# Moving one ScalarE copy ahead of the last exponentials in every second step of an attention pipeline

## The chip, the cores and the metric

The kernel runs on one core of a Trainium2 chip. The metric is the device time of one execution in microseconds (us). A core has five engines with an instruction queue each: TensorE (PE; its weight loads are listed apart as PEld), VectorE (DVE), ScalarE (ACT), GpSimd (POOL) and SyncE (SP, which here only starts DMAs). Each engine takes its instructions in the order in which the program gives them and waits for the others by semaphores.

## The reference, cut to what matters

Two layers, each a cross attention and then a mixture of experts, over x of 16 batches x 100 tokens x 256 and a context of 16 x 361 x 256:

```python
x = x + tanh(g_xattn[0]) * xattn0(layernorm(x), ctx)        # 16 heads of 16
x = x + tanh(g_ffn[0])   * moe0(layernorm(x))               # 8 experts, top 2
x = x + tanh(g_xattn[1]) * xattn1(layernorm(x), ctx)        # own keys and context keys
x = x + tanh(g_ffn[1])   * moe1(layernorm(x))               # shared expert, 15 experts, top 3, "+ x"

def xattn1(x, xa):                                          # the part that is touched
    p  = softmax(q @ k.T  * scale); pa = softmax(q @ ka.T * scale)
    out = (p @ v) * (1 - gate) + (pa @ va) * gate
    return out @ Wo + bo
def moe1(x):
    return shared_expert(x) + routed_experts(x) + x
```

The last `+ x` adds the normalised input itself (times the gate's tanh) to the residual.

## The kernel before, in words

The program has four stages: `attend0`, the first experts, `attend1`, the second experts. The change lies in `attend1`, in the program of ScalarE (`scalar`, from L1243 on).

`attend1` is a software pipeline of steps t = -1 to 19. The engines' programs are written out by hand; nothing else sets their order. In step t:

- PE computes the scores of batch t+1 by query (`by_query(t+1, u)`, L1438, four units u), from which DVE takes row maxima (`maxima`, L1100 and L1101). PE turns the maxima (`turn_max`, L1383), and DVE spreads them out (`take_max`, L1107).
- PE computes the scores of batch t by key with the maxima subtracted (`by_key(t, u)`, L1458 and L1464). ACT takes their exponentials (`exponents(t, u)`, L1286: two instructions, one for each half of the heads).
- PE sums up values with the probabilities of batch t-1 (`sum_up`, L1480), and projects keys, values and outputs (L1391, L1487). DVE normalises, mixes, and adds the output to the residual x (`residual(t-1)`, L1159).

The scores live in three pairs of PSUM banks that go round, in the order q(t+1,u), k(t,u), q(t+1,u+1), ... So unit 0 of the next batch by query, q(t+2,0), goes where k(t,3) half 0 was; the lines that make PE wait for it are

```python
            for before, half in ((n - 2, 1), (n - 1, 0)):       # scores_free, L1369 on
                if before >= 0:
                    k, at, v = score_uses[before]
                    pe.wait_ge(max_done if k == "q" else exp_done, (at * UNITS + v) * HALVES + half + 1)
```

Beside this, `attend1` prepares the second experts, one pair p of batches in every second step. For the pair p = (t-4)/2 of an even step t: DVE forms the moments, POOL a root, DVE refines it (L1815 to L1818) and writes the normalised rows `ex_xhat` (`prep.normed`, L1824, two instructions), near the end of its step. From `ex_xhat` SP starts a DMA, and ACT makes a copy scaled by the gate's tanh:

```python
    def scale_normed(act, p):
        act.wait_ge(xhat_ready, 2 * p + 2)
        need(act, base_step, 2 * (p - 1))
        act.activation(scaled_normed[p % 2][:, :, :], xhat[:, of_pair(p % XR), :], ACT.Copy, scale=tanhg[0:T, 0:1]).then_inc(sx_ready, 1)
```

(L2024 to L2027). POOL adds that copy to x (`add_normed`, L2031), and then a bias (L2034).

Of the kernel before, what the change touches and what calls it, by code (L numbers as in the profile page):

```python
# [46 lines left out]
def on(b):  # L47

    return not isinstance(b, int) or 0 <= b < B


def need(eng, sem, value):

    if not isinstance(value, int) or value > 0:
        eng.wait_ge(sem, value)
# [12 lines left out]
def pair_at(t):  # L68

    p = (t - 5) // 2  # L70
    return p if t % 2 == 1 and 0 <= p < PAIRED else None
# [836 lines left out]
def attend1(nc, m, consts, psum, xs, prep, early, fed, first, second):  # L908
# [11 lines left out]
    def key_batch(t):  # L920
        b = KEYED if t == -1 else t + NK - 1
        return b if t and b < B else None

    def x_batch(t):
        return t + 2 if 0 <= t < B - 2 else None
# [41 lines left out]
    def spread_out(t):  # L967
        return t in LIGHT or t in NO_VALUES
# [18 lines left out]
    def ring_bank(name, b):  # L987
        return ps_r[:, ring_at[name, b] % 2, :]
# [4 lines left out]
    def score_pair(kind, b, u, half):  # L993
        p = (2 * score_at[kind, b, u] + half) % PAIRS
        return ps_s[:, 2 * p:2 * p + 2, :]
# [247 lines left out]
    def scalar(act):  # L1243
        def take_key(b, i):
            name = ("key0", "key1")[i]
            act.wait_ge(ready[name], b - KEYED + 1)
            need(act, by_key_ready, (b - NK + 1) * UNITS)
            act.activation(kT[b % NK][:, i, T:KEYS], ring_bank(name, b)[:, 0:S], ACT.Identity, bias=bka[:, i:i + 1]).then_inc(taken[name], 1)

        def take_xT(b):  # L1250
            act.wait_ge(ready["xT"], b + 1)
            need(act, ready["value_own"], b - NX + 1)
            act.activation(xT[b % NX][:, :, :], ring_bank("xT", b)[:, 0:KC * T].rearrange("p (c t) -> p c t", c=KC),
                           ACT.Copy).then_inc(taken["xT"], 1)

        def take_own(b):
            act.wait_ge(ready["own"], b + 1)
            act.wait_ge(masks_set, 4)
            need(act, by_key_ready, (b - NQ + 1) * UNITS)
            bank = ring_bank("own", b)  # L1260
            for i in range(KC):
                for a in range(2):
                    act.activation(qz[b % NQ][:, i, a, :], bank[:, i * T:(i + 1) * T], ACT.Identity, bias=bqm[:, i, a:a + 1], scale=own[:, a:a + 1])
            for i in range(KC):
                last = act.activation(kT[b % NK][:, i, 0:T], bank[:, (KC + i) * T:(KC + i + 1) * T], ACT.Identity, bias=bqk[:, KC + i:KC + i + 1])
            last.then_inc(taken["own"], 1)

        def take_first_own():
            act.wait_ge(masks_set, 4)
            for i, name in enumerate(("own", "own_more")):  # L1270
                act.wait_ge(ready[name], 1)
                bank = ring_bank(name, 0)
                act.activation(kT[0][:, i, 0:T], bank[:, (KC + i) * T:(KC + i + 1) * T], ACT.Identity, bias=bqk[:, KC + i:KC + i + 1])
                for a in range(2):
                    last = act.activation(qz[0][:, i, a, :], bank[:, i * T:(i + 1) * T], ACT.Identity, bias=bqm[:, i, a:a + 1],
                                          scale=own[:, a:a + 1]).then_inc(first_own_taken, 1)
                act.wait_ge(first_own_taken, 2 * i + 2)
                act.sem_inc(taken[name], 1)

        def exponents(b, u):  # L1280
            r = TILES[u][1]
            act.wait_ge(by_key_ready, b * UNITS + u + 1)
            if u == 0:
                need(act, ready["sum_aux"], b - 1)
            for half in range(HALVES):
                act.activation(probs[b % 2][0:r, u, half * HH:(half + 1) * HH, :].rearrange("p (s h) t -> p s (h t)", s=2),  # L1286
                               score_pair("k", b, u, half)[0:r, :, 0:HS * T], ACT.Exp).then_inc(exp_done, 1)
                if u == 1 and pair_at(b) is not None:
                    prep.take_turn(act, pair_at(b), half, score_pair("k", b, 1, half))
            if u == 0 and pair_at(b - 1) is not None:  # L1290
                prep.take_logits(act, pair_at(b - 1), score_pair("k", b, 0, 1)[:, 0, :])

        def take_sum(b, i):
            name = ("sum_main", "sum_aux")[i]
            act.wait_ge(ready[name], b + 1)
            need(act, turned_ready, 2 * b + i - 1)
            act.activation(osb[i][:, :, 0:T], ring_bank(name, b)[:, 0:HG * T].rearrange("p (g t) -> p g t", t=T), ACT.Copy).then_inc(taken[name], 1)

        first.enter(act)
        act.wait_ge(w_loaded, 32)  # L1300
        fed.scalar(act, 0)
        early.scalar(act, EARLY_KEYS)
        take_xT(0)
        take_xT(1)
        take_first_own()
        fed.scalar(act, 1)
        take_own(1)
        for t in STEPS:
            if t == 4:
                second.enter(act)  # L1310
            if key_batch(t) is not None:
                take_key(key_batch(t), 0)
            if on(t):
                exponents(t, 0)
            if key_batch(t) is not None:
                take_key(key_batch(t), 1)
            if x_batch(t) is not None and t > 0:
                take_xT(x_batch(t))
            if on(t - 1):
                take_sum(t - 1, 0)  # L1320
            if on(t):
                exponents(t, 1)
            if t == 0:
                take_xT(x_batch(t))
            if on(t - 1):
                take_sum(t - 1, 1)
            if x_batch(t) is not None and not spread_out(t):
                take_own(x_batch(t))
            if B <= t <= B + 1:
                prep.early_scalar(act, range(t - B, t - B + 1))  # L1330
            if t == -1:
                fed.scalar(act, 2)
                fed.scalar(act, 3)
                second.leave(act)
            if on(t):
                exponents(t, 2)
            if x_batch(t) is not None and spread_out(t):
                take_own(x_batch(t))
            if t == 4:
                prep.scale_bias(act)  # L1340
            if on(t):
                exponents(t, 3)
            p = pair_at(t + 1)
            if p is not None and p < PAIRED - 1:
                prep.scale_normed(act, p)
            if t == B:
                prep.take_logits(act, PAIRED - 3, psum[:, 3, :])
            if t == B + 1:
                prep.take_turn(act, PAIRED - 2, 0, psum[:, 2:4, :])
                prep.take_turn(act, PAIRED - 2, 1, psum[:, 4:6, :])  # L1350
                prep.early_scalar(act, range(2, 3))
                prep.take_logits(act, PAIRED - 2, psum[:, 3, :])
                prep.early_scalar(act, range(3, 4))
            if t == B + 3:
                prep.take_turn(act, PAIRED - 1, 0, psum[:, 2:4, :])
                prep.take_turn(act, PAIRED - 1, 1, psum[:, 4:6, :])
                prep.scale_normed(act, PAIRED - 1)
                prep.early_scalar(act, range(4, 5))
                prep.take_logits(act, PAIRED - 1, psum[:, 3, :])

    def tensor(pe):
# [264 lines left out]
        pe.wait_ge(prep.logits_taken, PAIRED)  # L1626

    return Programs(sync, gpsimd, vector, scalar, tensor)


# [922 lines left out]
```

## Time and profile before

| | |
|---|---|
| median of 3 runs | 1201.78 us (1201.2 to 1202.86) |
| profiled execution | 1201.2 us, its span 1199.4 us |
| busy over the span | PE 1144.2 us (95%), DVE 624.3 (52%), ACT 475.3 (40%), POOL 391.8 (33%) |
| `attend1`'s steps | from about 555 us to 890 us; a step takes about 22 us |

Busy times of PE are modelled, so that a busy PE is not PE at its peak. "Idle before" an instruction, with the releaser behind an arrow, is time in which its engine had nothing else and waited for that releaser; "issue" is a wait for nothing that the profile shows. PEclk is the clock that TensorE was granted: 1.00 is 2.4 GHz, 0.50 is 1.2 GHz.

### The profile page before, as it was taken

Reading aid. Unit: us, or ns where it says so; the run is one execution under the profiler, and the core shown is the slowest. Engines: PE = TensorE matmul, PEld = TensorE weight load, DVE = VectorE, ACT = ScalarE, POOL = GpSimd, SP = SyncE. Lnnn points to the kernel's source line nnn. Section 1 sums busy time; section 2 is a strip of 40 time slices with the busy share of each in tenths; the row PEclk is TensorE's granted clock in tenths of the full one; section 3 lists DMA queues with packets and bytes.
Section 4 is the critical chain, followed back from the end, with each engine's and each line's share of the span. In section 5 each row is a group of like instructions: output and inputs, shape, how many; then the busy total and the mean of one; then the engine's idle time right before and its main releaser. Section 6 shows DMA issues by size and latency. Waiting matters only on the chain. (4 is left out here: it accounts for less than half of the span.)

```text
span 1199.4 us, 28945 instructions
## 1 busy us (share of the span) xinstructions
PE 1144.2 (95%) x11273; PEld 884.0 (74%) x11273; DVE 624.3 (52%) x1501; ACT 475.3 (40%) x1114; POOL 391.8 (33%) x413
## 2 busy tenths in 40 slices
PE   6999999977999999998999999999988999999998
PEld 4677777755999999985566666666655589999975
DVE  5777777776211111127887777678777412222226
ACT  3555555532333333314554454545454233333321
POOL 3676766642222222122000110110121255555410
PEclk9999999986999999999999999999999999999999
DMA  6001111403999899834012100100001379999965
GB/s 184 27 26 33 33 34 33 136 16 127 383 329 331 327 327 330 318 102 113 2 31 74 33 21 15 34 9 4 7 16 60 128 259 353 351 358 350 342 205 175
DMA packets 64391, 180.92 MB, mean 151 GB/s; under 512 B 10176, under 2 KB 36608, under 8 KB 55808
## 3 DMA queue, kind: packets, MB, share of 16 engines
q1 hardware_dynamic: 55088, 156.40, 38.3%
q0 software_dynamic: 8064, 22.03, 5.1%
q8 instruction: 91, 1.49, 0.5%
q10 hardware_dynamic: 1104, 0.64, 0.2%
q14 instruction: 44, 0.36, 0.1%
HBM read 163.11 MB, written 15.93 MB: 149 GB/s over the span
## 5 line engine op out<-in xcount | busy, mean ns | idle before, releaser
L2334 ACT ACTIVATE ex_hT<-kept_psum,ex_w 128x128 f32<-128x128 f32 x464 | 132.7, 369 | 294.8 <-PE kept_psum L2389 294.8
L2389 PE MATMUL kept_psum<-ex_xT,ex_w 128*128 128x128 f32 x1856 | 222.6, 276 | 0.0
L2296 DVE TENSOR_TENSOR ex_yt<-kept_psum,ex_b 128x256 f32<-128x256 f32 x84 | 35.7, 425 | 353.7 <-PE kept_psum L2400 353.7
L2389 PEld LDWEIGHTS kept_psum<-ex_xT,ex_w 128*128 128x128 f32 x1856 | 215.6, 193 | 0.3 <-DMA ex_w<-in_pack_in 0.2
L2400 PE MATMUL kept_psum<-ex_w,ex_hT 128*128 128x256 f32 x928 | 213.9, 379 | 0.0
L2400 PEld LDWEIGHTS kept_psum<-ex_w,ex_hT 128*128 128x128 f32 x928 | 170.1, 190 | 19.7
L2262 POOL DMA_INDIRECT ex_results<-ex_yt,ex_to_row x84 | 83.0, 988 | 254.6 <-DVE ex_yt L2296 254.6
L1286 ACT ACTIVATE at_probs<-kept_psum 120x800 f32<-120x800 f32 (+2 forms) x128 | 101.2, 841 | 97.0 <-PE kept_psum L1464 97.0
L1101 DVE TENSOR_REDUCE at_negmax<-kept_psum 100x2 f32<-100x722 f32 x128 | 115.4, 902 | 0.0
L570 ACT ACTIVATE at_probs<-kept_psum 120x800 f32<-120x800 f32 (+1 forms) x96 | 80.1, 836 | 73.3 <-PE kept_psum L693 73.2
L412 DVE TENSOR_REDUCE at_negmax<-kept_psum 120x8 bf16<-120x800 f32 (+1 forms) x96 | 90.6, 985 | 23.0 <-PE kept_psum L684 22.4
L331 POOL TENSOR_TENSOR at_sum<-at_probs 120x800 f32<-120x800 f32 (+1 forms) x47 | 76.8, 1634 | 74.7 <-ACT at_probs L570 74.5
L2255 POOL DMA_INDIRECT ex_xt<-ex_normed,ex_from_row x84 | 81.8, 974 | 50.5 <-DVE ex_from_row L1989 25.4
L1100 DVE TENSOR_REDUCE at_negmax<-kept_psum 100x2 f32<-100x200 f32 x128 | 46.4, 362 | 53.4 <-PE kept_psum L1438 52.1
L1809 POOL TENSOR_TENSOR ex_r<-ex_var,kept_mhalf 100x2 f32<-100x2 f32 x16 | 11.3, 705 | 185.6 <-DVE ex_var L1804 185.6
L1438 PE MATMUL kept_psum<-at_kT,at_qz 32*100 32x461 f32 x512 | 66.1, 585 | 3.3 <-ACT at_probs L1286 2.1
L1458 PE MATMUL kept_psum<-at_qz,at_kT 32*120 32x200 f32 (+2 forms) x1024 | 60.7, 350 | 5.2 <-DVE at_negmax L1101 4.6
L693 PE MATMUL kept_psum<-at_negmax,at_identb 120*120 120x400 bf16 (+1 forms) x192 | 50.4, 345 | 7.5 <-DVE at_negmax L412 7.5
L1458 PEld LDWEIGHTS kept_psum<-at_qz,at_kT 32*120 32x120 f32 (+2 forms) x1024 | 40.9, 173 | 20.3 <-issue 16.2
L641 PE MATMUL kept_psum<-at_ctx,at_wk 128*128 128x361 f32 x128 | 47.9, 499 | 7.6 <-DMA at_bk<-in_L_xattn_bk 6.8
L1487 PE MATMUL kept_psum<-at_wkv_aux,at_ctx 128*120 128x256 f32 (+1 forms) x192 | 48.9, 393 | 0.9 <-DVE ex_yt L2296 0.9
L659 PE MATMUL kept_psum<-at_wv,at_ctx 128*120 128x256 f32 (+1 forms) x192 | 48.3, 387 | 0.0
(256 smaller groups left out, 1674.5 us busy)
## 6 DMA issues: line engine op xcount, KB each, us to landing
ex_w<-in_pack_in SPq DMA_DIRECT2D x32, 1028.0 KB, 6.6
ex_w<-in_pack_out SPq DMA_DIRECT2D x32, 1024.0 KB, 7.7
ex_w<-in_pack_in SPq DMA_DIRECT2D x52, 514.0 KB, 5.4
ex_w<-in_pack_out SPq DMA_DIRECT2D x52, 512.0 KB, 6.1
at_ctx<-in_ctxT SPq DMA_DIRECT2D x31, 361.0 KB, 3.6
ex_normed<-ex_xhat SPq DMA_DIRECT2D x16, 200.0 KB
ex_w<-ex_results SPq DMA_DIRECT2D x6, 400.0 KB
ex_sw<-in_L_ffn_sW SPq DMA_DIRECT2D x2, 1024.0 KB
```

The lines of the kernel that those rows point to most:

```text
L331: pool.tensor_tensor(sum2[0:r, :, :], p[:, :, 0:T2], p[:, :, T2:T], ALU.add).then_inc(sum2_done, 1)
L412: dve.tensor_reduce(negmax[0:r, half, :].rearrange("p (s h) -> p s h", h=HS), by_head, AX, ALU.max, negate=True).then_inc(max_done, 1)
L570: act.activation(probs[t % 2][0:r, j, half * HH:(half + 1) * HH, :].rearrange("p (s h) t -> p s (h t)", s=2), score_pair(t, j, half)[0:r, ...
L1101: dve.tensor_reduce(by_strip[:, :, HS + u], pair[0:T, :, T:KEYS], AX, ALU.max, negate=True).then_inc(max_done, 1)
L1286: act.activation(probs[b % 2][0:r, u, half * HH:(half + 1) * HH, :].rearrange("p (s h) t -> p s (h t)", s=2), score_pair("k", b, u, half)[ ...
L1438: last = pe.matmul(score_pair("q", b, u, strip // 2)[0:T, strip % 2, 0:KEYS], qz[b % NQ][rows, i, a, :], kT[b % NK][rows, i, :], start=Tru ...
L1458: pe.matmul(score_pair("k", b, u, strip // 2)[0:r, strip % 2, i * 2 * T:(i + 1) * 2 * T], kT[b % NK][rows, i, k0:k0 + r], qz[b % NQ][rows, ...
L2255: pool.indirect_dma_start(xt[t % GATHERS][:, :], None, xhd, bass.IndirectOffsetOnAxis(from_row[:, t:t + 1], 0)).then_inc(gathered[t % GATH ...
L2262: pool.indirect_dma_start(ways, bass.IndirectOffsetOnAxis(to_row[:, t:t + 1], 0), yt[t % SCATTERS][:, :], None).then_inc(scattered[t % SCA ...
L2334: last = act.activation(hT[t % N][:, c, :], ps_h[:, (t * U + u) % N, i * P:(i + 1) * P], ACT.Gelu, bias=w1[t % N][:, B1 + c:B1 + c + 1])
L2389: last = pe.matmul(ps_h[:, (t * U + u) % N, i * P:(i + 1) * P], w1[t % N][:, c * ff + f:c * ff + f + P], xT[t % N][:, c, :], start=(c == 0 ...
L2400: last = pe.matmul(ps_y[:, t % N, 0:D], hT[t % N][:, c, :], w2[t % N][:, c * D:(c + 1) * D], start=(c == 0), stop=(c == FC - 1))
```

## The change

In ScalarE's program of `attend1`, the block with `prep.scale_normed` now stands before `exponents(t, 3)`. The semaphores and the waits of both are the same as before. The other engines' programs are word for word the same.

```diff
             if t == 4:
                 prep.scale_bias(act)
-            if on(t):
-                exponents(t, 3)
             p = pair_at(t + 1)
             if p is not None and p < PAIRED - 1:
                 prep.scale_normed(act, p)
+            if on(t):
+                exponents(t, 3)
             if t == B:
                 prep.take_logits(act, PAIRED - 3, psum[:, 3, :])
```

`pair_at(t + 1)` is a pair in the even steps 4 to 18; in steps 16 and 18 there is no `exponents`, so the order changes in six steps: 4, 6, 8, 10, 12 and 14.

ScalarE in step 4, the first of the six. `at_probs` (L1286) are the exponentials, `ex_sb` (L2022) is a bias that is scaled once, `ex_scaled_normed` (L2027) is the copy, `at_kT` (L1248) are keys that ACT takes out of PSUM in step 5:

```order
 L1286 ACTIVATE at_probs_227<-kept_psum 120x800 x2
 L2022 ACTIVATE ex_sb_221<-ex_sb_221,kept_tanhs 128x256
-L1286 ACTIVATE at_probs_227<-kept_psum 120x800 x2
 L2027 ACTIVATE ex_scaled_normed_223<-ex_xhat,kept_tanhs 100x512
+L1286 ACTIVATE at_probs_227<-kept_psum 120x800 x2
 L1248 ACTIVATE at_kT_79<-kept_psum,at_bka 128x361
 L1286 ACTIVATE at_probs_226<-kept_psum 100x800 x2
```

The two exponentials of unit 3 now stand behind the copy; what follows in step 5 stands where it stood.

ScalarE in step 14, the last of the six, where units 2 and 3 stood in a row and no keys are taken any more:

```order
 L1286 ACTIVATE at_probs_227<-kept_psum 121x800 x2
 L1297 ACTIVATE at_oa<-kept_psum 128x4x100
-L1286 ACTIVATE at_probs_227<-kept_psum 120x800 x4
+L1286 ACTIVATE at_probs_227<-kept_psum 120x800 x2
 L2027 ACTIVATE ex_scaled_normed_224<-ex_xhat,kept_tanhs 100x512
+L1286 ACTIVATE at_probs_227<-kept_psum 120x800 x2
 L1286 ACTIVATE at_probs_226<-kept_psum 100x800 x2
 L1297 ACTIVATE at_om<-kept_psum 128x4x100
```

The copy has moved from behind the fourth unit to between the third and the fourth.

## Rows read from the trace of the kernel before

**Rows 1.** Groups of the page: busy us, mean ns | idle before, releaser.

```profile
L1286 ACT ACTIVATE at_probs<-kept_psum 120x800 f32<-120x800 f32 (+2 forms) x128 | 101.2, 841 | 97.0 <-PE kept_psum L1464 97.0
```

**Rows 2.** Windows, steps 4 to 14: length, busy (x instructions) by engine, PEclk, DMA share, GB/s.

```profile
640.00:880.00 240.00, 233.60 (x3244) 152.57 (x3246) 184.89 (x434) 118.33 (x222) 27.85 (x31) 1.00 0.06 17
```

**Rows 3.** Timeline, ACT, steps 4 and 5: start, us, engine, line, [idle before <-releaser].

```profile
660.86 1.57 ACT L1286 ACTIVATE at_probs<-kept_psum 120x800 f32<-120x800 f32 x2 [3.17 <-PE kept_psum L1464]
...
663.43 0.72 ACT L2027 ACTIVATE ex_scaled_normed<-ex_xhat,kept_tanhs 100x512 f32<-100x512 f32 x1 [1.01 <-DVE ex_xhat L1824]
...
665.37 0.56 ACT L1248 ACTIVATE at_kT<-kept_psum,at_bka 128x361 f32<-128x361 f32 x1 [1.21 <-PE kept_psum L1391]
```

**Rows 4.** Timeline, PE and DVE, the same place.

```profile
661.69 0.25 PE L1383 MATMUL kept_psum<-kept_ident,at_negmax 100*128 100x100 f32 x1
661.87 1.03 PE L1438 MATMUL kept_psum<-at_kT,at_qz 32*100 32x461 f32 x8
...
662.66 0.74 DVE L1824 TENSOR_SCALAR ex_xhat<-kept_x,ex_mv,ex_rstd 100x256 f32<-100x256 f32 x2
...
663.85 1.48 PE L1391 MATMUL kept_psum<-at_ctx,at_wkv_aux 128*128 128x361 f32 x4 [0.94 <-DVE kept_x L1159]
664.19 0.36 DVE L1100 TENSOR_REDUCE at_negmax<-kept_psum 100x2 f32<-100x200 f32 x1
...
665.51 0.94 PE L1458 MATMUL kept_psum<-at_qz,at_kT 32*100 32x200 f32 x16 [0.18 <-DVE at_negmax L1101]
```

**Rows 5.** Timeline, the same place two steps on (steps 6 and 7).

```profile
705.73 1.57 ACT L1286 ACTIVATE at_probs<-kept_psum 120x800 f32<-120x800 f32 x2 [3.57 <-PE kept_psum L1464]
...
706.74 1.03 PE L1438 MATMUL kept_psum<-at_kT,at_qz 32*100 32x461 f32 x8
...
707.51 0.72 ACT L2027 ACTIVATE ex_scaled_normed<-ex_xhat,kept_tanhs 100x512 f32<-100x512 f32 x1 [0.22 <-DVE ex_xhat L1824]
...
707.92 1.48 PE L1391 MATMUL kept_psum<-at_ctx,at_wkv_aux 128*128 128x361 f32 x4 [0.15 <-DVE kept_x L1159]
708.27 0.36 DVE L1100 TENSOR_REDUCE at_negmax<-kept_psum 100x2 f32<-100x200 f32 x1
```

**Rows 6.** Timeline, step 5: a unit by query, and DVE, idle, taking its maxima.

```profile
667.96 1.03 PE L1438 MATMUL kept_psum<-at_kT,at_qz 32*100 32x461 f32 x8
...
669.06 0.37 DVE L1100 TENSOR_REDUCE at_negmax<-kept_psum 100x2 f32<-100x200 f32 x1 [2.60 <-PE kept_psum L1438]
```

**Rows 7.** Timeline, the ends of steps 12 and 14.

```profile
836.77 1.57 ACT L1286 ACTIVATE at_probs<-kept_psum 120x800 f32<-120x800 f32 x2 [1.23 <-PE kept_psum L1464]
...
838.36 0.72 ACT L2027 ACTIVATE ex_scaled_normed<-ex_xhat,kept_tanhs 100x512 f32<-100x512 f32 x1
...
876.24 1.57 ACT L1286 ACTIVATE at_probs<-kept_psum 120x800 f32<-120x800 f32 x2 [3.00 <-PE kept_psum L1464]
...
877.82 0.72 ACT L2027 ACTIVATE ex_scaled_normed<-ex_xhat,kept_tanhs 100x512 f32<-100x512 f32 x1
...
878.71 0.38 PE L1464 MATMUL kept_psum<-at_shift,at_sel 32*100 32x400 bf16 x4 [0.52 <-DVE at_shift L1107]
```

**Rows 8.** Waits, 640 to 880 us: who waited for whom, us in total, times, longest.

```profile
POOL kept_x L2031 <- ACT ex_scaled_normed L2027: 57.9, 6, 10.5
...
PE kept_psum L1438 <- ACT at_probs L1286: 1.0, 1, 1.0
```

**Rows 9.** Windows of 1 us at the end of the first attention (columns of rows 2).

```profile
252.00:253.00 1.00, 0.59 (x2) 0.27 (x2) 1.00 (x2) 0.00 (x0) 1.00 (x2) 0.58 0.00 0
258.00:259.00 1.00, 1.00 (x14) 0.60 (x7) 1.00 (x2) 0.00 (x0) 0.56 (x1) 0.51 0.00 0
269.00:270.00 1.00, 1.00 (x9) 0.76 (x8) 0.33 (x1) 0.00 (x0) 0.00 (x0) 0.61 0.00 0
```

**Rows 10.** Timeline, PE, in the same stretch.

```profile
254.63 1.70 PE L684 MATMUL kept_psum<-at_qz,at_kT 32*120 32x200 f32 x16 [0.41 <-ACT ex_xTr L1841]
...
268.39 1.25 PE L729 MATMUL kept_psum<-at_wo,at_oT 128*100 128x256 f32 x4 [2.87 <-DVE kept_x L462]
```

## The prediction

> **What bounds the kernel now.** I read the page first: PE is busy for 95% of the span, so what is asked of any edit is whether PE comes to wait. Then the windows of the touched stretch: from 640 to 880 us PE is busy for 233.6 of 240 us, at the full clock [rows 2]. ACT is busy for only 118 us there, and most of its idle time ahead of the exponentials is a wait for PE (97.0 us over the stage, [rows 1]). Taken by its share, ACT has plenty of room, and a copy of 0.72 us could stand anywhere on it. So the third view is the timeline, which tells not how busy ACT is but who waits for it, and when.
>
> In step 4 the exponentials of unit 3 start at 660.86 [rows 3]. One takes 0.84 us [rows 1], so half 0 ends at 661.70. PE starts the unit q(6,0) into those banks at 661.87 [rows 4], 0.17 us later. In step 6 it is 705.73 + 0.84 + 0.17 = 706.74, and PE starts at 706.74 [rows 5]. The same sum meets PE's start to 0.02 us at the ends of steps 8, 10, 12 and 14 too (four more of this pattern; in step 14 it is the unit by key of batch 15 that waits). The list of waits hardly shows this one (1.0 us in one instance, [rows 8]), because PE has just ended its turn of the maxima (661.69 + 0.25, [rows 4]). It is nevertheless a tight link: the exponential's first half sets PE's next start, with no slack at all.
>
> **What the change does to that link.** Nothing is added or removed; six copies trade places with six pairs of exponentials. The copy waits for `ex_xhat`, and ACT takes its instructions in order, so the exponentials now queue behind that wait. `ex_xhat` is written at 662.66 to 663.40 in step 4 [rows 4], that is 2.54 us after the exponentials could have started. No DVE instruction ahead of it needs the exponentials of unit 3, so it comes neither earlier nor later. The copy itself already started the moment `ex_xhat` was there (663.43, after 1.01 us of idling for it, [rows 3]), so it gains nothing from standing earlier. Who reads the copy is POOL alone, which has waited for it for some 10 us each time and on which nobody waits soon [rows 8]. And the ACT instruction behind the copy, the keys at 665.37, waits for PE by 1.21 us [rows 3]; taking the copy out of its way is worth nothing. Hence there is no term on the gain side.
>
> **Cost of one stall.** Two activations in a row take 1.57 us where one takes 0.84 [rows 1, 3]: they overlap by 0.11, so the exponentials start 0.72 - 0.11 = 0.61 us after the copy.
>
> - Step 4: new start 663.43 + 0.61 = 664.04, against 660.86: 3.18 us late. PE's q(6,0) moves from 661.87 to 665.05. Part of this is absorbed, since PE afterwards waited 0.94 us for DVE anyway, and DVE, busy with `ex_xhat`, the residual and the maxima's spreading, came to the maxima of q(6,0) only at 664.19 [rows 4]. An idle DVE starts them 1.10 us after the unit's start (667.96 to 669.06, [rows 6]), so now at 666.15: 1.96 us late. PE's next unit by key waits for those maxima (0.18 us of idling, [rows 4]), 1.32 us behind their start: 667.47 against 665.51, again 1.96. PE's own work between, 1.03 + 1.48 us from 665.05, ends at 667.56 by the modelled ends and is level with it.
> - Step 6: no group of roots is due on DVE, `ex_xhat` is earlier. 707.51 + 0.61 = 708.12 against 705.73: 2.39 late; q(8,0) at 709.13, its maxima at 710.23 against 708.27 [rows 5]: 1.96 late as well. Both kinds of step end at the same lateness, because the start of `ex_xhat` fixes ACT and DVE alike.
> - Steps 8 and 10 repeat 4 and 6 (3.19 and 2.39 us late at the exponentials): 1.96 each.
> - Step 12: 838.36 + 0.61 - 836.77 = 2.20 [rows 7]. PE's next work is a value projection that waited for nobody, so I take all of it.
> - Step 14: 877.82 + 0.61 - 876.24 = 2.19, less the 0.52 us for which PE then waited on DVE's `at_shift` [rows 7]: 1.67.
>
> Is it given back later in the step? From the maxima on, PE, ACT and DVE are late by the same amount, and the loop has no outside clock: the DMAs are at 6% of their engines [rows 2]. The experts behind it start from the routing of the last pair. I take nothing back. Sum of the stalls: 4 x 1.96 + 2.20 + 1.67 = 11.7 us. The bounds on this term are 0 (all absorbed by slack that I did not see) and the whole lateness of the exponentials, 2 x 3.18 + 2 x 2.39 + 2.20 + 2.19 = 15.5. The rows that carry the absorption are exact to 0.1 us, so I stay at 11.7.
>
> **The clock.** PE would now stand still from 661.94 to 665.05 in steps 4 and 8 (3.1 us) and for about 2.1 to 2.4 us in the four others. In this stretch the clock was 1.00 with no wait above about 1 us [rows 2, 8]. Elsewhere in this trace it did fall: after a wait of 2.87 us ending at 268.39, to 0.61 in the microsecond from 269 [rows 9, 10], and at 252, with 0.59 us of work in that microsecond and waits of 1.1 us around it. It came back at about 259 [rows 9], 4.4 us after dense work had begun at 254.63 [rows 10]. At half clock the unit of 16 matmuls takes 1.70 us [rows 10] where its like takes 0.94 at full clock [rows 4]. So a fall costs up to half of the 3 to 4.4 us of dense work done before the clock is back: 1.5 to 2.2 us, and I take 1.7, since part of a step is latency that doesn't scale. The bounds are 0 (it holds at every stall) and 6 x 2.2 = 13 us. The two stalls of 3.1 us are longer than the one after which it fell, the four others lie between that one and the waits at which it held; I count both of the first and two of the others: 4 x 1.7 = 6.8 us.
>
> The Trainium skill, "TensorE: Matmul & The Clock Gate", section "A second HAM failure mode: psum-queue depth-cycling", says that small idles between groups of matmuls that go round PSUM banks can be enough to make the clock swing between its two levels, and that throughput then suffers from the repeated slowing and warming. The waits of about 1 us in this attention do not bear that out (the clock is 1.00 there), the fall at 252 does. By that rule all six stalls would count, and the sum would be 6 x 1.7 = 10.2 instead of 6.8.
>
> **Sum.** The profiled execution took 1201.2 us (span 1199.4 and 1.8 around it), the median of the runs shown is 0.6 above it. 1201.2 + 11.7 + 6.8 = 1219.7; on the median, 1220.
>
> **The rivals.**
> - The stalls alone, the clock holds throughout: 1201.8 + 11.7 = 1213.5. For it: the clock never moved between 640 and 880, and PE works densely on both sides of each gap. Against it: the fall after 2.87 us.
> - The clock falls at every stall and stays down longer: 1201.8 + 11.7 + 13 = 1226.5, or 1230 with the upper bound of the stalls. For it: at 269 and at 252 the clock was down for longer than the wait that brought it down. Against it: PE there had little work. The first half of this case, a fall at every stall, is what the rule of the page above would make of the kernel.
> - No slower than before, by one mechanism: the slack of the step. PE's waits for DVE after q(t+2,0) (0.94 and 0.15 us, [rows 4, 5]) would have to swallow the lateness. That holds as long as `ex_xhat` is ready no later than about 0.3 us after the scores of unit 3; above 1 us of lateness it is slower in every row read. It is ready 1.6 to 2.5 us after. Its price would be nothing, 1201.8; the copies being off the path behind the exponentials could not make it faster, as the keys at 665.37 show.
> - The change doesn't do what it says: ACT's order is the same in effect, if `ex_xhat` were always ready. The two waits of 1.01 and 0.22 us in the order of before, already behind 1.57 us of exponentials [rows 3, 5], rule it out.
>
> **How the numbers follow.** Stalls with the clock falling at some of them: 0.60, 1216 to 1224. Stalls alone: 0.25. Falls at all of them and long: 0.12. No slower: 0.03. The range from 1212 to 1227 takes in the stalls alone with a little less lateness, and most of the third case. A measurement of this kernel can tell 0.2% (2.4 us) from no change. Slower by more than that 0.97, within it 0.02, faster 0.01.
>
> **What would show it.** In the profile of the changed kernel, each of the six copies starts after a long idle time of ACT that `ex_xhat` ends (in step 4 the 3.17 + 1.57 + 1.01 = 5.8 us of [rows 3]), and the exponentials follow it at once. The list of waits has PE L1438 (and once L1458) waiting for ACT L1286, about 3 us twice and 2 to 2.4 us otherwise. The span from the maxima of q(6,0) to those of q(8,0) grows by about 2 us, and by more if PEclk dips below 1.00 behind the stall; the experts' stage keeps its length. The prediction is wrong if PE shows no such waits, if the steps between two stalls get shorter by what the stall cost, or if the clock stays at 1.00 in all six, when the time is 1213.

## The result, and the profile after

The changed kernel takes 1220.8 us (median of 6 runs, 1218.7 to 1225.4) against 1202.7 us (median of 6, 1201.2 to 1203.8) for the kernel before: ratio 1.0155, 95% interval 1.0136 to 1.0174. It is slower by 18 us. The forecast was 1220, in a range from 1212 to 1227.

The page of the changed kernel, with the groups' columns as in [rows 1]:

```profile
span 1218.2 us, 28945 instructions
...
PE 1152.7 (95%) x11273; PEld 887.6 (73%) x11273; DVE 624.2 (51%) x1501; ACT 473.8 (39%) x1114; POOL 391.0 (32%) x413
...
L1286 ACT ACTIVATE at_probs<-kept_psum 120x800 f32<-120x800 f32 (+2 forms) x128 | 101.0, 840 | 78.6 <-PE kept_psum L1464 78.6
```

By sums alone, little speaks for 18 us. The work is the same, PE is still busy for 95%, and ACT waits for PE before its exponentials even less than before (78.6 us against 97.0 in [rows 1]), because part of that wait is now spent in front of the copy. The loss shows in the timeline and in the clock. Timeline of the changed kernel at the end of step 4, the place of [rows 3, 4]:

```profile
663.39 0.25 PE L1383 MATMUL kept_psum<-kept_ident,at_negmax 100*128 100x100 f32 x1
...
665.13 0.72 ACT L2027 ACTIVATE ex_scaled_normed<-ex_xhat,kept_tanhs 100x512 f32<-100x512 f32 x1 [5.74 <-DVE ex_xhat L1824]
...
665.76 1.54 ACT L1286 ACTIVATE at_probs<-kept_psum 120x800 f32<-120x800 f32 x2
...
666.67 1.63 PE L1438 MATMUL kept_psum<-at_kT,at_qz 32*100 32x461 f32 x8 [3.03 <-issue]
...
668.24 2.53 PE L1391 MATMUL kept_psum<-at_ctx,at_wkv_aux 128*128 128x361 f32 x4
668.35 0.37 DVE L1100 TENSOR_REDUCE at_negmax<-kept_psum 100x2 f32<-100x200 f32 x1 [2.38 <-PE kept_psum L1438]
...
670.70 0.94 PE L1458 MATMUL kept_psum<-at_qz,at_kT 32*100 32x200 f32 x16
...
670.80 0.56 ACT L1248 ACTIVATE at_kT<-kept_psum,at_bka 128x361 f32<-128x361 f32 x1 [3.50 <-PE kept_psum L1391]
```

ACT now idles for 5.74 us (the 3.17, 1.57 and 1.01 us of [rows 3] in one piece), copies, and then does the exponentials. PE, which in [rows 4] began q(6,0) 0.18 us after the start of its turn of the maxima, stands still for 3.03 us behind that turn. Behind the stall come two matmul groups that are too long: 1.63 us for q(6,0) where [rows 4] has 1.03, and 2.53 us for the keys where it has 1.48. The reason stands in the column ahead of the last two of the windows of the changed kernel (columns of [rows 2]):

```profile
665.00:666.00 1.00, 0.00 (x0) 0.00 (x0) 0.97 (x3) 0.87 (x2) 0.07 (x1) 1.00 0.08 23
666.00:667.00 1.00, 0.33 (x4) 0.29 (x8) 0.00 (x0) 1.00 (x2) 1.00 (x1) 0.99 0.73 138
667.00:668.00 1.00, 1.00 (x8) 0.00 (x0) 0.00 (x0) 0.30 (x1) 0.92 (x2) 0.50 0.99 330
...
670.00:671.00 1.00, 1.00 (x10) 0.31 (x12) 0.62 (x1) 0.20 (x1) 0.00 (x0) 0.81 0.00 0
```

PE did nothing in the microsecond from 665, worked again from 666.7, and at about 667 the clock fell to half (1.2 GHz) until about 670.4. The same dip stands behind the stalls of steps 6, 8 and 10 and not behind those of 12 and 14, as these windows of the changed kernel show:

```profile
715.00:716.00 1.00, 1.00 (x5) 0.41 (x2) 0.29 (x2) 0.00 (x0) 1.00 (x1) 0.50 0.86 315
...
763.00:764.00 1.00, 1.00 (x8) 0.01 (x2) 0.00 (x0) 0.21 (x1) 0.92 (x2) 0.50 0.95 327
...
811.00:812.00 1.00, 1.00 (x8) 0.25 (x2) 0.14 (x1) 0.00 (x0) 1.00 (x2) 0.50 0.00 0
...
856.00:857.00 1.00, 1.00 (x11) 0.51 (x4) 0.44 (x2) 0.10 (x1) 0.93 (x1) 1.00 0.04 11
...
898.00:899.00 1.00, 1.00 (x48) 0.92 (x48) 0.00 (x0) 0.81 (x2) 1.00 (x2) 1.00 0.07 16
```

The waits of PE from 640 to 900 us, to set against [rows 8]:

```profile
PE kept_psum L1438 <- issue: 12.6, 5, 3.0
PE kept_psum L1458 <- ACT at_probs L1286: 2.1, 1, 2.1
```

These are the six stalls, 14.7 us in sum (3.0 us in steps 4 and 8, 2.2 in 6 and 10, 2.0 and 2.1 in 12 and 14). For five of them the list names no releaser ("issue"); only the sixth is put down to the exponentials. A stall that the list gives to nobody is thus not one without a cause. Here its end tells it: in all six steps PE starts 0.91 to 0.96 us after the exponentials have begun (in step 4 at 666.67, after 665.76), and one of them takes 0.82 us. That is 0.1 us less than the 1.01 us of [rows 3, 4].

Where the 18 us are: the distance from one copy (L2027) to the next, in the profiled execution of each kernel. In before and after, the copy marks the moment at which `ex_xhat` is there, so the distances tell how much longer each pair of steps became.

| from the copy in step | before | after | longer by |
|---|---|---|---|
| 4 to 6 | 44.08 | 47.57 | 3.49 |
| 6 to 8 | 44.88 | 48.34 | 3.46 |
| 8 to 10 | 44.09 | 47.52 | 3.43 |
| 10 to 12 | 41.88 | 45.37 | 3.49 |
| 12 to 14 | 39.46 | 41.53 | 2.07 |
| 14 to the next | 18.55 | 19.97 | 1.42 |

Together 17.4 us. The four stalls with a dip of the clock cost 3.5 us, the two without 2.1 and 1.4. The spans of these two executions differ by 18.8 us. The one of after was already late by 1.7 us at the first copy (665.13 against 663.43), and by 2.0 us at 50 us (the first residual of the first attention, DVE L462, starts at 49.64 against 47.63), long before anything changed. From the last copy of the table to the end of the span it takes 302.8 us, against 303.0 before: what was lost stays lost, but for 0.3 us.

### The profile page after: what moved, and what is told of

It is laid out like the page before. It is cut to its first block and busy times, and to the rows that moved or that the text cites. A ratio compares the mean times of both kernels' runs of the same rounds, so it can differ in the third digit from the quotient of the medians.

```text
span 1218.2 us, 28945 instructions
## 1 busy us (share of the span) xinstructions
PE 1152.7 (95%) x11273; PEld 887.6 (73%) x11273; DVE 624.2 (51%) x1501; ACT 473.8 (39%) x1114; POOL 391.0 (32%) x413
## 5 line engine op out<-in xcount | busy, mean ns | idle before, releaser
L1286 ACT ACTIVATE at_probs<-kept_psum 120x800 f32<-120x800 f32 (+2 forms) x128 | 101.0, 840 | 78.6 <-PE kept_psum L1464 78.6
L1438 PE MATMUL kept_psum<-at_kT,at_qz 32*100 32x461 f32 x512 | 68.6, 605 | 15.8 <-issue 13.3
L684 PE MATMUL kept_psum<-at_qz,at_kT 32*120 32x200 f32 (+1 forms) x768 | 47.2, 361 | 1.4 <-ACT at_qz L561 0.7
```

The source lines that it names most:

```text
L1438: last = pe.matmul(score_pair("q", b, u, strip // 2)[0:T, strip % 2, 0:KEYS], qz[b % NQ][rows, i, a, :], kT[b % NK][rows, i, :], start=Tru ...
```

## The experiments

The theory after the result: the exponentials' half 0 releases PE, so their wait for `ex_xhat` stalls PE; each stall leaves some 2 us of lateness, and 1.5 us more if it brings the clock down. The rivals: the copy or its place costs, not the wait; the dips are harmless; the lateness is given back later. Line numbers in the kernels of the experiments can be some lines higher than here.

**Copy between the two halves.** From the changed kernel (`exponents` was given a third argument, which halves it does):

```diff
             p = pair_at(t + 1)
+            if on(t):
+                exponents(t, 3, range(1))
             if p is not None and p < PAIRED - 1:
                 prep.scale_normed(act, p)
             if on(t):
-                exponents(t, 3)
+                exponents(t, 3, range(1, HALVES))
```

> The copy of the normalised rows stands between the two halves of the exponentials of unit 3, in the same six steps; its wait for the rows and its work are those of the changed kernel. Theory (TensorE's unit q(t+2,0) waits for half 0 of these exponentials; half 1 is needed only by the unit by key that follows, at 665.51 in step 5 of the kernel before): half 0 starts as before, half 1 is ready at 664.04 + 0.84 + 0.17 = 665.05, still in time. So no stall: 1202.7 us within 0.5, TensorE's waits for the exponentials gone, clock 1.00. Rival (any place ahead of the end of unit 3 costs, since half 1 is late just the same, or the copy itself disturbs ScalarE): 1214 to 1221.

Measured: 1203.45 us against 1203.23, ratio 1.0002 (0.9987 to 1.0018). The timeline of this kernel at the end of step 4:

```profile
663.05 0.84 ACT L1286 ACTIVATE at_probs<-kept_psum 120x800 f32<-120x800 f32 x1 [3.17 <-PE kept_psum L1466]
...
664.06 1.03 PE L1440 MATMUL kept_psum<-at_kT,at_qz 32*100 32x461 f32 x8
...
665.63 0.72 ACT L2029 ACTIVATE ex_scaled_normed<-ex_xhat,kept_tanhs 100x512 f32<-100x512 f32 x1 [1.74 <-DVE ex_xhat L1826]
...
666.26 0.82 ACT L1286 ACTIVATE at_probs<-kept_psum 120x800 f32<-120x800 f32 x1
...
667.70 0.94 PE L1460 MATMUL kept_psum<-at_qz,at_kT 32*100 32x200 f32 x16 [0.18 <-DVE at_negmax L1101]
```

ACT waits for the rows all the same (1.74 us), and half 1 is 2.5 us later than right behind half 0. But half 0 is not late, PE starts q(6,0) 0.17 us behind it, and half 1 ends at 667.08, 0.6 us before the unit by key that needs it. With 0.2 us between the medians, and 2.2 us at most by the interval, the whole cost of the change hangs on one of the two halves.

**The copy ahead of both halves, of rows that are ready.** From the kernel before. In steps 6 to 14 the copy takes the place that it has in the changed kernel, but copies the rows of the pair before; step 4 keeps its old order (the conditions for this are not shown). The kernel thus leaves out that the right rows are copied:

```diff
-                prep.scale_normed(act, p)
+                prep.scale_normed(act, p, 1)      # 1: rows and wait of pair p - 1
...
-            need(dve, sx_ready, p - XR + 1)
+            need(dve, sx_ready, p - XR + 2)
...
+        pool.wait_ge(xhat_ready, 2 * p + 2)       # in add_normed
```

> The copy stands ahead of both exponentials of unit 3 as in the changed kernel, in the five steps 6 to 14, but copies the rows of the pair before, which have been ready for two steps (in step 4 the order is that of the kernel before); GpSimd waits for the new rows by itself. It leaves out that the right rows are copied. Theory (the wait for the rows costs, not the copy or its place): ScalarE does the copy in the time in which it waits for TensorE anyway (3.0 to 3.6 us in steps 6, 8, 10 and 14, 1.2 us in step 12), so 1202.7 us within 0.5 and no dip of the clock. Rival (the 0.61 us of copy ahead of the exponentials costs by itself): up to 5 x 0.6 = 3 us more, 1205.7.

Measured: 1203.1 us against 1203.23, ratio 1.0000 (0.9985 to 1.0014). ACT in step 8 of this kernel:

```profile
748.49 0.77 ACT L2029 ACTIVATE ex_scaled_normed<-ex_xhat,kept_tanhs 100x512 f32<-100x512 f32 x1
...
752.21 1.56 ACT L1286 ACTIVATE at_probs<-kept_psum 120x800 f32<-120x800 f32 x2 [2.96 <-PE kept_psum L1466]
```

The copy stands in what was the wait for PE, of which 2.96 us are left. The place and the work are free to within 1.7 us, so the 3 us of the rival are excluded; the wait costs. The clock did dip once in this stretch, which is taken up at the end.

**Filling the stalls.** In the changed kernel, matmuls whose result is overwritten, behind `turn_max(t)` (the kernel has such matmuls at other places already, L1376 to L1378):

```diff
+        FILLED = {5: 18, 7: 13, 9: 18, 11: 13}
...
                 turn_max(t)
+            if t in FILLED:
+                for _ in range(FILLED[t]):
+                    pe.matmul(score_pair("q", t + 1, 0, 0)[:, 0, 0:P], ident[:, :], wa[:, 0, 0:P], start=True, stop=True)
```

> The changed kernel, with matmuls of 128 columns whose result is overwritten put on TensorE between its turn of the maxima and q(t+2,0), that is into the stalls of steps 4, 6, 8 and 10: 18, 13, 18 and 13 of them, 0.145 us each, 2.6 and 1.9 us. The stalls stay, only the clock should hold. Theory (two terms: 1.96 us of lateness a stall, and 1.5 us for each fall of the clock, of which the profile of the changed kernel shows four): the clock is 1.00 there and the time 1220.8 - 4 x 1.5 = 1214.8, 1213.5 to 1215.5. Rival (the dips are by the way, the whole 18 us is lateness, the slow units only fill time that would be waited): no gain, 1220 to 1221.5. If the added matmuls reach beyond the exponentials the gain is smaller by that.

Measured: 1217.14 us, ratio 1.0116 (1.0097 to 1.0135), between the two expectations. The clock was 1.00 from 640 to 930 us, but the filling was too long. Timeline of this kernel:

```profile
663.52 4.20 PE L1538 MATMUL kept_psum<-at_wkv_aux,kept_ident 128*128 128x128 f32 x36
...
665.80 1.54 ACT L1286 ACTIVATE at_probs<-kept_psum 120x800 f32<-120x800 f32 x2
...
667.65 1.03 PE L1438 MATMUL kept_psum<-at_kT,at_qz 32*100 32x461 f32 x8
```

18 calls are 36 instructions and take 4.20 us, 0.23 us a call. I had read 0.145 from a burst in which 8 instructions are only 4 calls. q(6,0) could have started at 665.80 + 0.91 = 666.71 and started at 667.65. So the run was inconclusive on the size and was repeated with the right number, in all six stalls:

```diff
-        FILLED = {5: 18, 7: 13, 9: 18, 11: 13}
+        FILLED = {5: 12, 7: 9, 9: 12, 11: 9, 13: 8, 15: 8}
```

> The changed kernel with overwritten matmuls in all six stalls, fewer of them than in the run filled in four: 12, 9, 12, 9, 8 and 8 calls. There a call took 0.23 us (36 records in 4.20 us), not 0.145, so that they reached 0.9 and 0.5 us beyond the exponentials; now they take 2.8, 2.1 and 1.9 us and end before them. Theory: the clock holds in all six, and what is left is lateness alone, 4 x 1.96 + 2.07 + 1.42 = 11.3 us: 1202.9 + 11.3 = 1214.2, ratio 1.0094 (1.008 to 1.0105). Rival (the overshoot was not what kept the gain small; falls of the clock cost less than 1.5 us): no better than the run filled in four, ratio 1.0116 or above.

Measured: 1213.07 us, with 1201.29 for the kernel before beside it, ratio 1.0097 (1.0078 to 1.0115). The windows and the timeline of this kernel:

```profile
640.00:900.00 260.00, 254.97 (x3524) 172.28 (x3524) 189.56 (x446) 123.94 (x232) 29.78 (x32) 1.00 0.06 16
```

```profile
664.54 1.54 ACT L1286 ACTIVATE at_probs<-kept_psum 120x800 f32<-120x800 f32 x2
...
665.46 1.03 PE L1438 MATMUL kept_psum<-at_kT,at_qz 32*100 32x461 f32 x8 [0.33 <-issue]
666.42 1.48 PE L1391 MATMUL kept_psum<-at_ctx,at_wkv_aux 128*128 128x361 f32 x4
666.55 0.37 DVE L1100 TENSOR_REDUCE at_negmax<-kept_psum 100x2 f32<-100x200 f32 x1 [1.79 <-PE kept_psum L1438]
```

PE "works" for 255 of 260 us, 12.6 more than in the changed kernel, at the full clock, and does nothing useful in what was added; the groups behind the stall have their old lengths, 1.03 and 1.48 us. The distances between the copies are now longer than before by 1.90, 1.88, 1.87 and 1.88 us where they were longer by 3.5, and still by 2.07 and 1.42 for the last two. This separates the two terms: 11.0 us of lateness, and 1.6 us for each dip. The time agrees with what was expected, ratio 1.0097 against 1.0094; the rival's 1.0116 lies just above the interval.

**The last two stalls alone.** The changed order only for the pairs 4 and 5 (steps 12 and 14):

```diff
             p = pair_at(t + 1)
-            if p is not None and p < PAIRED - 1:
+            if p in (4, 5):
                 prep.scale_normed(act, p)
             if on(t):
                 exponents(t, 3)
+            if p is not None and p < PAIRED - 1 and p not in (4, 5):
+                prep.scale_normed(act, p)
```

> The change in steps 12 and 14 alone; steps 4, 6, 8 and 10 have the order of the kernel before. In the profile of the changed kernel these two stalls cost 2.07 and 1.42 us with the clock at 1.00. Theory: the stalls are independent of each other and add up: 1202.7 + 3.5 = 1206.2, clock 1.00. Rival (stalls of 2.1 us can also bring the clock down, by luck of when they fall): 1206.2 + 1.5 for one or two, up to 1209.2. Second rival (the lateness of the last steps is given back before the experts' stage): 1202.7 to 1204.

Measured: 1208.11 us, ratio 1.0034 (1.0014 to 1.0054), that is 4.1 us with some 2.4 us either way. It excludes that nothing is lost and can't tell 3.5 from 6.5 us. The profiled execution shows the rival of luck at work; windows of this kernel:

```profile
839.00:840.00 1.00, 0.32 (x4) 0.35 (x8) 0.00 (x0) 1.00 (x2) 1.00 (x1) 0.81 0.60 145
840.00:841.00 1.00, 1.00 (x8) 0.10 (x4) 0.00 (x0) 0.30 (x1) 0.92 (x2) 0.50 0.13 45
...
884.00:885.00 1.00, 1.00 (x28) 1.00 (x31) 0.00 (x0) 0.99 (x2) 1.00 (x2) 0.50 0.06 16
...
887.00:888.00 1.00, 1.00 (x18) 0.79 (x20) 0.45 (x2) 0.00 (x0) 0.00 (x0) 0.80 0.00 0
```

Here the clock fell behind both stalls, with PE's waits of the same lengths (2.04 and 2.09 us) behind which it held in the changed kernel. From copy to copy it was 3.68 and 2.97 us longer than before, that is 2.07 + 1.61 and 1.42 + 1.55. So a stall of 2 us brought the clock down in this execution and not in that of the changed kernel. Each kernel was profiled once, so this pair alone can't tell whether the execution or the kernel makes the difference; the end of the document has a pair that can.

**The other way round: less on VectorE at that place.** From the kernel before, `LATER` is the pairs 0 to 3:

```diff
             if on(t + 1):
                 maxima(t + 1, 0)
+            if pair_at(t) in LATER:
+                prep.normed(dve, pair_at(t))
...
             p = pair_at(t + 1)
-            if p is not None:
+            if p is not None and p not in LATER:
                 prep.normed(dve, p)
...
                 take_sum(t - 1, 0)
+            if pair_at(t) in LATER:
+                prep.scale_normed(act, pair_at(t))
             if on(t):
                 exponents(t, 1)
...
-            if p is not None and p < PAIRED - 1:
+            if p is not None and p < PAIRED - 1 and p not in LATER:
                 prep.scale_normed(act, p)
```

> From the kernel before: for the pairs 0 to 3 (steps 4, 6, 8, 10) VectorE writes the normalised rows one step later, behind the maxima of q(t+2,0), where it is idle for 2.6 us, and ScalarE copies them behind its take of the first sums. Theory (the same spot, at the end of an even step, is where VectorE's 1.5 to 2.3 us for these rows make it late for the maxima of q(t+2,0)): the unit by key that follows starts 2.42 us after q(t+2,0) instead of 3.64 in steps 4 and 8 and 2.85 in steps 6 and 10, so 2 x 1.2 + 2 x 0.43 = 3.3 us faster: 1199.6, ratio 0.9973. Rival (the time is taken back later in the step by the moved work, in front of the second unit's maxima or of ScalarE's exponentials): no change, ratio 0.999 to 1.001.

Measured: 1199.84 us (11 runs) against 1201.29 (15 runs), ratio 0.9978 (0.9967 to 0.9990): faster than the kernel before by 2.6 us by this ratio (1.2 to 4.0), with 3.3 expected; the medians are 1.5 us apart. Timeline of this kernel:

```profile
663.52 1.03 PE L1443 MATMUL kept_psum<-at_kT,at_qz 32*100 32x461 f32 x8
...
664.62 0.37 DVE L1101 TENSOR_REDUCE at_negmax<-kept_psum 100x2 f32<-100x200 f32 x1
...
665.95 0.94 PE L1463 MATMUL kept_psum<-at_qz,at_kT 32*100 32x200 f32 x16
...
667.59 0.74 DVE L1829 TENSOR_SCALAR ex_xhat<-kept_x,ex_mv,ex_rstd 100x256 f32<-100x256 f32 x2
...
671.05 0.71 ACT L2032 ACTIVATE ex_scaled_normed<-ex_xhat,kept_tanhs 100x512 f32<-100x512 f32 x1
```

The maxima start 1.10 us behind q(6,0), where [rows 4] has 2.32, and the unit by key follows 2.43 us behind it instead of 3.64. The rows are now written 4.1 us behind the start of q(6,0) and not 0.8 us behind it, where DVE was idle, and no wait of PE for them shows from 640 to 900 us.

## Why the prediction was right, point by point

- *Half 0 of the exponentials sets PE's start, without slack.* Shown: the copy between the halves costs nothing that could be measured, the copy ahead of both costs 18 us.
- *The copy costs nothing, the wait for the rows does; no gain to set against it.* Shown by the copy of ready rows for five of the six steps, ratio 1.0000.
- *Lateness of a stall.* Forecast 1.96 four times, 2.20 and 1.67, in sum 11.7. Measured 1.88 on average, 2.07 and 1.42, in sum 11.0 us. The terms were a little too large. In steps 4 to 10 the 0.08 us too much is the link to PE: I added 0.61 and 1.01 us to the copy's start, and it is 0.63 and 0.91. The last term was off most: I took the wait of 0.52 us that [rows 7] show for all that could be absorbed, and of the forecast 2.19 us 0.77 were missing at the next copy.
- *Nothing is given back.* Behind the last stall the changed kernel gives back 0.3 us (302.8 us to the end of the span, against 303.0). The run with all stalls filled lost 1.0097 x 1201.3 - 1201.3 = 11.7 us (9.4 to 13.8), which agrees with the 11.0 of its stalls.
- *A fall of the clock costs 1.7 us.* Measured 1.6: 3.47 - 1.88 in steps 4 to 10, and 1.61 and 1.55 in the run with the last two stalls. The working started from 3 to 4.4 us of dense work at half clock; the 4.4 is read from [rows 9, 10], the 3 stands in no row shown.
- *It falls at both long stalls and two of the four others.* The count met the profiled execution (four), the reason given for it did not hold: the step that picked by length failed. It fell behind the stalls of 3.0 us and behind both of 2.2 us in steps 6 and 10, held behind the two of 2.0 to 2.1 us, and fell behind just those in another run. What decides whether a stall of 2 us brings it down is open, and that four came out is in part luck. The median of the changed kernel lies 18.1 us above that of before, which leaves (18.1 - 11.0) / 1.6, an estimate of four to five falls of six; only the profiled execution shows them.
- The rule of the Trainium skill that was weighed ("TensorE: Matmul & The Clock Gate", section "A second HAM failure mode: psum-queue depth-cycling"), read as a fall at every stall, made 10.2 us of this term. The trace does not bear out every stall (four of six), but it does bear out that small idles can do it: from 640 to 900 us two kernels of the experiments dipped once each, in a step with no wait of PE above 1.02 us.
- *What would show it.* I wrote that the list of waits would name the exponentials as the releaser. It does for one stall of six and says "issue" for the rest.

## What to carry to other kernels

An engine that is busy for 40% can still be on the path at a few instants of each step. Before a waiting instruction is moved ahead of another, ask when what it waits for is ready (here 2.5 us after the other could start), which of the two has a reader with no slack, and whether a part of it, one half, is all that this reader needs. When the bound engine is TensorE, add to the lateness the clock that it may lose behind the stall, here 1.6 us on top of 1.9.

## What the runs showed of the hardware that was not expected

- In the kernel with the copy of ready rows (at 875 us) and in the one with the later rows (at 871) the clock dipped once in this stretch, in a step where PE had waited for 1.02 us at most. Windows of the first of the two:

```profile
875.00:876.00 1.00, 0.97 (x8) 0.29 (x8) 0.93 (x4) 1.00 (x2) 0.00 (x0) 0.67 0.00 0
876.00:877.00 1.00, 1.00 (x5) 0.41 (x2) 0.52 (x3) 0.22 (x1) 0.00 (x0) 0.50 0.00 0
```

  Its timeline of PE just ahead:

```profile
872.88 0.95 PE L1460 MATMUL kept_psum<-at_qz,at_kT 32*120 32x200 f32 x16 [0.81 <-DVE at_negmax L1101]
...
875.03 1.61 PE L1440 MATMUL kept_psum<-at_kT,at_qz 32*100 32x461 f32 x8 [1.02 <-ACT at_probs L1286]
```

  The execution of before shows the same waits with no dip.
- At 567 us, before the first step that any of the changes touches, the kernel with the later rows dipped too. First a row of the kernel before with its window, then the same two of the kernel with the later rows:

```profile
566.89 0.36 PE L1398 MATMUL kept_psum<-kept_ident,at_xhat 100*128 100x100 f32 x2 [1.08 <-DVE at_xhat L1090]
...
565.00:575.00 10.00, 8.05 (x89) 5.64 (x82) 6.82 (x18) 5.13 (x11) 0.00 (x0) 1.00 0.01 2
```

```profile
566.97 0.36 PE L1403 MATMUL kept_psum<-kept_ident,at_xhat 100*128 100x100 f32 x2 [1.07 <-DVE at_xhat L1091]
...
565.00:575.00 10.00, 8.37 (x78) 5.85 (x74) 6.74 (x17) 4.23 (x10) 0.00 (x0) 0.83 0.01 2
```

  The same instructions, the same wait to 0.01 us, and the clock fell in one execution only. So whether it falls behind a short wait is not settled by the length of the wait, and some 1.6 us can come and go between executions. The 21 executions of before that ran beside the first four experiments lie between 1201.2 and 1207.9 us, with a mean granted clock of 0.983 to 0.990; how much of that is falls of this kind no run shows.
- The clock fell here behind waits of about 1 us, where I had taken about 1 us as safe from [rows 2, 8].
- A call of an f32 matmul with 128 columns is two instructions and costs 0.23 us in a dense burst (36 records in 4.20 us).
